# Attention scores formed a second time, transposed, in a post-norm decoder layer with routed experts

## The diff under test

Scores are formed twice. `qk` is as before, and `cm` now takes only the negated maximum, two heads in one reduction for each kind of attention. `sh` transposes these maxima, and VectorE adds them to a spare row of the transposed queries, which meets a row of ones in the keys; the mask sits in a second spare row of the keys. `tk` then forms the scores transposed, keys on partitions, already less their maximum, and `ex` takes one exponential for two heads straight into the form that `pv` needs. `ct`, `st`, `sm`, `cn`, `sn` and `pr` are gone. The sums of the probabilities come from columns of ones in the values, so `pv` keeps the two heads of each pair apart, and VectorE brings rows and sums together. The six banks of scores are three pairs, rotated over the visits of `qk` and `tk`; all other stages share two banks up to the last visit. The copies of `av`, `ax`, `cx`, `sx` and `ck` go from VectorE to ScalarE. ORDER is a new list. Cut to its core:

```diff
+        def out_place(n):
+
+            if n < TAIL:
+                return 6 + n % RO
+            return (4, 6 + TAIL % RO, 6 + (TAIL + 1) % RO)[(n - TAIL) % 3]
+
+        def pairs_of(v):
+
+            return (0, 2, 1)[v % PAIRS], (1, 0, 2)[v % PAIRS]
+
+        def visit_read(v, half):
+
+            stage, i = VISITED[v]
+            return (negmax_ready, MAXED["cm", 2 * i + half] + 1) if stage == "qk" else (probs_ready, EXPED["ex", 2 * i + half] + 1)
+
+        def kinds_of(i):
+
+            return range(0 if i < GROUPS else 1, 2 if i >= LAG else 1)
...
             def out_slot(n):
-                if n >= RO:
-                    pe.wait_ge(out_free, n - RO + 1)
-                return out_bank[n % RO]
-
-            def pt_slot(n):
-                if n >= RP:
-                    pe.wait_ge(*pt_read(n - RP))
-                return pt_bank[n % RP]
+                if n == TAIL:
+                    pe.wait_ge(*visit_read(len(VISITED) - 1, 1))
+                    pe.wait_ge(*visit_read(len(VISITED) - 2, 1))
+                elif n >= RO:
+                    pe.wait_ge(*out_slot_read(n - RO if n < TAIL else n - 3))
+                return bank[out_place(n)]
+
+            def score_strips(v):
+
+                if v >= 1:
+                    pe.wait_ge(*visit_read(v - 1, 0))
+                if v >= 2:
+                    pe.wait_ge(*visit_read(v - 2, 1))
+                return [scores[:, pairs_of(v)[j // 2], j % 2] for j in range(HG)]
 
...
+                elif stage == "sh":
+                    pe.wait_ge(negmax_ready, MAXED["cm", 4 * i + 3] + 1)
+                    dst = out_slot(slot)
+                    for kind, h in halves(i):
+                        last = nc.tensor.transpose(dst[:, kind * S:(kind + 1) * S], negmax[0:S, i % 2, kind], ident[0:S, 0:S])
+                    last.then_inc(out_full, 1)
+                elif stage == "tk":
+                    pe.wait_ge(*out_read("sh", i // 2))
+                    strips = score_strips(VISIT[stage, i])
+                    if i < GROUPS:
+                        u, g, m, p = group(i)
+                        for c in range(KC):
+                            for j in range(HG):
+                                at = slice(32 * j, 32 * j + 32)
+                                last = mm(strips[j][0:KP, c * S:(c + 1) * S], keysT[at, u % 2, m, p, c * KP:(c + 1) * KP], qz[at, 0, u % 2, m, p],
+                                          start=True, stop=True)
+                    if i >= LAG:
+                        u, g, m, p = group(i - LAG)
+                        for j in range(HG):
+                            at = slice(32 * j, 32 * j + 32)
+                            last = mm(strips[j][0:S, EXP_AT:EXP_AT + S], KTs[at, u % 2, m, p], qz[at, 1, u % 2, m, p], start=True, stop=True)
+                    last.then_inc(score_full, 1)
                 elif stage == "pv":
+                    pe.wait_ge(probs_ready, EXPED["ex", 4 * i + 3] + 1)
                     dst = out_slot(slot)
-                    for kind, h, at in halves(i):
+                    for kind, h in halves(i):
                         u, m = divmod(h, C)
-                        kc, kp, probsT = (KC, KP, probsTC) if kind == "c" else (1, S, probsTS)
-                        pe.wait_ge(pt_free, COPIED[kind + "t", kc * (2 * h + 1) + kc - 1] + 1)
-                        pe.wait_ge(out_free, OUT["cv", KC * u + KC - 1] + 1 if kind == "c" else OUT["sv", u] + 1)
-                        v = values[0:KP, u % 2] if kind == "c" else vrows[0:S, u % 2:u % 2 + 1]
+                        blocks, kp, v = (range(KC), KP, values[0:KP, u % 2]) if kind == 0 else ((KC,), S, vrows[0:S, u % 2:u % 2 + 1])
+                        pe.wait_ge(*out_read(*(("cv", KC * u + KC - 1) if kind == 0 else ("sv", u))))
                         for p in range(2):
-                            for c in range(kc):
+                            at = (2 * kind + p) * S
+                            for c, b in enumerate(blocks):
                                 for j in range(HG):
                                     cols = ((m * HG + j) * 3 + p) * HD
-
                                     last = mm(dst[32 * j:32 * j + 32, at:at + S], v[:, c, cols:cols + 32],
-                                              probsT[0:kp, (2 * h + p) % RT, c, j * S:(j + 1) * S],
-                                              start=p == 0 and c == 0, stop=p == 1 and c == kc - 1)
+                                              probsT[0:kp, b, (2 * i + p) % RT, j], start=c == 0, stop=c == len(blocks) - 1)
                     last.then_inc(out_full, 1)
...
+                        last = v.scalar_tensor_tensor(qz[:, 1, i % 2, m], src[:, m * S:(m + 1) * S].unsqueeze(1).to_broadcast([128, 2, S]),
+                                                      col("sqb", m), qmask[:, :].unsqueeze(2).to_broadcast([128, 2, S]), ALU.add, ALU.mult)
+                    last.then_inc(dve_read, 1)
+                    src = full(slot + 1)[:, 0:C * S].rearrange("p (c s) -> p c s", c=C)
+                    for p in range(2):
+                        last = v.scalar_tensor_tensor(KTs[:, i % 2, :, p], src, hmask[:, p:p + 1],
+                                                      k_bias[:, 1, :, p:p + 1].to_broadcast([128, C, S]), ALU.mult, ALU.add)
+                    last.then_inc(dve_read, 1)
...
+                elif stage == "sh":
+                    src = full(slot)[:, 0:2 * S].rearrange("p (k s) -> p k s", k=2)
+                    ks = slice(halves(i)[0][0], halves(i)[-1][0] + 1)
+                    for p in range(2):
+                        to = qz[:, ks, i // C % 2, i % C, p]
+                        last = v.scalar_tensor_tensor(to, src[:, ks], hmask[:, 1 - p:2 - p], to, ALU.mult, ALU.add)
+                    last.then_inc(dve_read, 1)
                 elif stage == "pv":
-                    src = full(slot)
-                    dve.wait_ge(pt_free, COPIED["pr", i] + 1)
-                    for kind, h, at in halves(i):
-                        u, m = divmod(h, C)
-                        been_used(kind + "y", u - 1)
-                        last = v.tensor_tensor((OTc if kind == "c" else OTs)[:, 0, m], src[:, at:at + S], recipsT[:, i % 2, at:at + S], ALU.mult)
-                    last.then_inc(out_free, 1)
-                elif stage in ("cn", "sn"):
-                    u, m = divmod(i, C)
-                    dve.wait_ge(probs_ready, all_probs(kind, 2 * i + 1))
-                    of_heads = sums[kind][0:S, u, m * HB:(m + 1) * HB]
-                    v.reciprocal(of_heads, of_heads).then_inc(recips_ready, 1)
+                    src = full(slot)[:, 0:4 * S].rearrange("p (k h s) -> p k h s", k=2, h=2)
+                    ks = slice(halves(i)[0][0], halves(i)[-1][0] + 1)
+                    dve.wait_ge(lower_ready, i + 1)
+                    if i:
+                        dve.wait_ge(heads_ready, i)
+                    link(v.scalar_tensor_tensor(row_sums[:, ks], src[:, ks, 1], hmask[:, 0:1], lower_heads[:, i % 2, ks, 0], ALU.mult, ALU.add))
+                    v.scalar_tensor_tensor(head_rows[:, ks], src[:, ks, 0], hmask[:, 0:1], lower_heads[:, i % 2, ks, 1], ALU.mult, ALU.add)\
+                        .then_inc(dve_read, 1)
+                    linked()
+                    link(v.stream_shuffle(head_sums[:, ks], row_sums[:, ks], SWAPPED))
+                    linked()
+                    link(v.reciprocal(head_sums[:, ks], head_sums[:, ks]))
+                    for kind, h in halves(i):
+                        been_used("cs"[kind] + "y", h // C - 1)
+                    linked()
+                    dve.wait_ge(*out_read(stage, i))
+                    v.tensor_tensor(OT[:, ks, i % C], head_rows[:, ks], head_sums[:, ks], ALU.mult).then_inc(heads_ready, 1)
                 elif stage in ("ay", "cy", "sy"):
                     k = open_norm(stage, i)
...
                 elif stage == "cm":
-                    n, j = divmod(i, HG)
-                    u, g, m, p = group(n)
-                    at = g * HG + j
-                    if at == 0:
-                        dve.wait_ge(mask_in[u % 2], 16 * (u // 2 + 1))
-                    if j == 0 and n >= 2:
-                        dve.wait_ge(pt_full, PT["ct", KC * (n - 1) - 1] + 1)
-                    dve.wait_ge(score_full, SCORED["qk", n] + 1)
-
-                    v.tensor_tensor_reduce(out=probsC[0:S, i % (2 * HG)], in0=score_bank[j][0:S, 0:KX], in1=masks[0:S, u % 2],
-                                           scale=-1.0, scalar=3.0e38, op0=ALU.add, op1=ALU.min,
-                                           accum_out=negmax["c"][0:S, u, at:at + 1]).then_inc(scores_masked, 1)
-                elif stage == "sm":
-                    u, g, m, p = group(i)
-                    dve.wait_ge(score_full, SCORED["qk", i + LAG] + 1)
-                    v.tensor_reduce(negmax["s"][0:S, u, g * HG:(g + 1) * HG],
```

(169 more changed lines are left out.)

275 lines of the change are left out of this document (103 added, 172 removed), and 27 rows, old and new, of the table ORDER.

## The program it belongs to

```python
x = layernorm(x + attn1(x))                    # one head of 256
# x-attention: 16 heads of 16, 375 context tokens, mask added to the scores
ca = mha(x, ctx, mask, ...)                    # softmax(q k^T / 4 + mask) v
h  = self_output(ca, x, ...)                   # projection, residual, norm with gain and shift
sa = mha(h, h, None, ...)                      # 16 heads, 112 keys
h  = self_output(sa, h, ...)
h  = self_output(gelu(h @ fi_w + fi_b), h, ...)
x  = layernorm(x + h)
# 8 experts, each token to the one of highest centroid score
x  = layernorm(x + experts(x))
```

## Where the time went without the edit

| | before |
|---|---|
| time, median of 3 runs (lowest to highest) | 390.45 us (389.74 to 390.95) |
| span of the profiled execution | 392.0 us |
| TensorE busy | 378.6 us (97%) |
| TensorE weight load busy | 321.0 us (82%) |
| VectorE busy | 255.9 us (65%) |
| ScalarE busy | 245.1 us (63%) |
| ScalarE copies of transposed probabilities, L1331 | 128 of 543 ns, 65.3 us |
| ScalarE exponentials of self scores, L1322 | 128 of 358 ns, 43.7 us, and 26.7 us of accumulator reads |
| accumulator reads of L1064 on VectorE | 10.6 us |
| VectorE, query scaling, L957, 224 columns | 32 of 442 ns |
| VectorE work of L971, L989, L995, L1030, L1040, L1046 | 3.4 + 7.5 + 6.1 + 3.0 + 11.0 + 9.7 = 40.7 us |
| chain of waits, share of TensorE | 85% |

### One profiled run, no edit

One profiled execution on the slowest core, in us unless ns is written; L12 is line 12 of the kernel. 1 busy time (PEld: TensorE's weight loads), 2 busy tenths in 40 slices (PEclk: granted clock), 3 DMA queues, 4 the chain that ended last, 5 costly groups with the idle time before them and its releaser, 6 DMA issues.

```text
span 392.0 us, 10254 instructions
## 1 busy us (share of the span) xinstructions
PE 378.6 (97%) x3630; PEld 321.0 (82%) x3630; DVE 255.9 (65%) x883; ACT 245.1 (63%) x821; POOL 128.2 (33%) x257
## 2 busy tenths in 40 slices
PE   8999999999999999999999999999999999989992
PEld 8876887888878888888888888878889998979671
DVE  5468787788767778688687944555868765224431
ACT  1107767998887988998989899599422252222230
POOL 5231315115024032133130404314646456622331
PEclk9999999999999999999999999999999999989997
DMA  7981170200403112052000003783000459999100
GB/s 214 305 268 41 26 215 35 85 2 1 125 1 85 43 41 79 18 215 95 14 2 3 13 3 129 316 321 133 16 25 29 150 173 391 424 424 421 63 14 32
DMA packets 14278, 48.89 MB, mean 125 GB/s; under 512 B 2048, under 2 KB 8672, under 8 KB 12304
## 3 DMA queue, kind: packets, MB, share of 16 engines
q1 hardware_dynamic: 12256, 35.58, 26.9%
q0 software_dynamic: 1824, 12.35, 7.7%
q10 hardware_dynamic: 144, 0.26, 0.2%
HBM read 41.44 MB, written 4.91 MB: 118 GB/s over the span
## 4 chain that ended last, share of the span: by engine, by line
PE 85%; ACT 6%; DMA 5%; DVE 2%; issue 1%; POOL 1%; POOLq 0%; DVEq 0%; ACTq 0%
PE bank_pt L711 14%; PE bank_out L546 12%; PE bank_scores L695 7%; PE bank_out L733 6%; PE bank_out L571 6%; PE bank_out L532 6%; PE bank_out L539 5%; PE bank_out L757 5%; PE bank_scores L560 5%; DMA arena<-x_slots 5%; PE bank_pt L747 4%; PE bank_out L600 3%; ACT arena L1322 2%; PE bank_scores L701 2%; ACT L1322 1%
## 5 line engine op out<-in xcount | busy, mean ns | idle before, releaser
L1311 ACT ACTIVATE arena<-arena,negmaxc 112x375 f32<-112x375 f32 x128 | 77.1, 607 | 19.4 <-DVE negmaxc L1064 19.0
L1064 DVE CUSTOM_DVE_ANT_0 arena<-bank_scores,arena 112x375 f32<-112x375 f32 x128 | 65.6, 541 | 17.2 <-PE bank_scores L701 12.1
L1331 ACT ACTIVATE arena<-bank_pt 125x448 f32<-125x448 f32 (+1 forms) x128 | 65.3, 543 | 15.3 <-PE bank_pt L711 11.2
L711 PE MATMUL bank_pt<-ident,arena 112*125 112x112 f32 (+1 forms) x512 | 70.0, 271 | 0.0
L711 PEld LDWEIGHTS bank_pt<-ident,arena 112*125 112x125 f32 (+1 forms) x512 | 62.8, 175 | 7.1 <-issue 0.9
L546 PE MATMUL bank_out<-arena 128*112 128x256 f32 (+1 forms) x224 | 57.8, 383 | 0.0
L1322 ACT ACTIVATE arena<-bank_scores,negmaxs 112x112 f32<-112x112 f32 x128 | 43.7, 358 | 1.1 <-DVE negmaxs L1070 0.3
L1377 ACT ACTIVATE arena<-bank_scores,consts 128x128 f32<-128x128 f32 x64 | 18.2, 369 | 40.1 <-PE bank_scores L560 40.1
L546 PEld LDWEIGHTS bank_out<-arena 128*112 128x112 f32 (+1 forms) x224 | 37.0, 181 | 7.2 <-issue 1.8
L1432 POOL TENSOR_TENSOR vareps<-meanvar,scal 112x1 f32<-112x1 f32 (+1 forms) x47 | 9.4, 200 | 99.8 <-DVE meanvar L935 91.8
L560 PE MATMUL bank_scores<-arena 128*128 128x128 f32 x256 | 30.4, 276 | 0.9 <-issue 0.9
(11 more groups left out here) (193 smaller groups left out, 660.2 us busy)
## 6 DMA issues: line engine op xcount, KB each, us to landing
arena<-moe SPq DMA_DIRECT2D x8, 2048.0 KB, 11.4
arena<-ctxT SPq DMA_DIRECT2D x8, 375.0 KB, 3.7
arena<-mask SPq DMA_DIRECT2D x8, 164.1 KB, 3.4
x_slots<-arena SPq DMA_DIRECT2D x8, 130.0 KB, 2.4
arena<-x_slots SPq DMA_DIRECT2D x8, 130.0 KB, 5.7
arena<-weights SPq DMA_DIRECT2D x2, 512.0 KB, 6.9
arena<-rows SPq DMA_DIRECT2D x1, 1024.0 KB, 13.6
arena<-weights SPq DMA_DIRECT2D x1, 1024.0 KB, 6.2
```

Source lines behind the costliest of these rows:

```text
L711: last = nc.tensor.transpose(dst[0:kp, j * S:(j + 1) * S], probs[0:S, (n % 2) * HG + j, c * kp:(c + 1) * kp], ident[0:S, 0:S])
L1064: v.tensor_tensor_reduce(out=probsC[0:S, i % (2 * HG)], in0=score_bank[j][0:S, 0:KX], in1=masks[0:S, u % 2], scale=-1.0, scalar=3.0e38, op ...
L1311: a.activation(probsC[0:S, i % (2 * HG)], probsC[0:S, i % (2 * HG)], ACT.Exp, bias=negmax["c"][0:S, u, at:at + 1], scale=-1.0, accum_out=s ...
L1331: a.activation(probsT[0:kp, n % RT, c], pt_bank[PT[stage, i] % RP][0:kp, 0:HG * S], ACT.Copy).then_inc(pt_free, 1)
```

## A guess before measuring

The prediction took TensorE to bound the kernel: about 16 us less work there turns 390 into 374 us, and 4 us charged for waits on two banks makes 378 us, range 366 to 391.

## Measured

The kernel now needs 8.9% more time.

The changed kernel takes 424.87 us (median; 422.83 to 428.14) against 390.38 us for the kernel before on the same chip: the ratio is 1.0895, 95% interval 1.0846 to 1.0943. It is slower by 34.5 us. The profiled execution has a span of 423.3 us, where the one before had 392.0.

A forecast was written before the change was run, and what follows sets the result against it.

The forecast's parts named there:

- The chance of slower: Whole kernel: chance 0.17 that the change makes it slower, against 0.78 for faster by over 0.3%.
- ScalarE did leave the race: ScalarE: 128 exponentials at 607 ns and 128 copies at 543 ns go, 80 wide exponentials come, so it loses most load.
- The gain of 16 us on TensorE: TensorE's own work: transposes removed less transposed scores added, about 16 us saved, 390 becoming 374 us.
- the 512 transposes of probabilities: TensorE, L711: 70.0 us busy removed by the change, taken as 64 to 70 us after overlap.
- the 1,024 small score matmuls: TensorE: transposed scores added, 32 partitions with 112 columns, priced from L701 at 47 to 52 us.
- The step that failed: TensorE waiting on the two banks left for projections, small transposes and first FFN layer: charged 4 us.
- strongest counter-case: VectorE, long maxima ahead of reads of the two banks, paces TensorE: 0.14 us at some 160 fills, 22 us; 396 us.
- A second term: VectorE's total busy time after the change: near 265 us, over 80% busy in the middle.
- The heads' product with its sums: VectorE: work on the heads' product and its sums, 20 times five operations, about 38 us.
- The maxima: VectorE: L1064, its accumulator reads and L1070 (96 us) become 128 reductions at 614 ns, about 84 us.
- the shift: VectorE: 40 added operations of up to 224 columns at some 440 ns, 18 us.
- the estimate from L701 of the kernel before: TensorE: price per transposed score instruction, from 256 of L701's at 50 ns each and weight loads at 47 ns each.

## Afterwards

### Why the prediction was wrong

The forecast was 378 us, 366 to 391; measured were 424.9 us against 390.4, slower by 9%. The chance of slower had been given as 0.17.

What held: TensorE bounded the kernel before, and its work did shrink. ScalarE did leave the race, 245 to 158 us. The gain of 16 us on TensorE was near, partly by luck. Counted from start to start, with each line at the pace of its undisturbed runs (the 30th percentile), the 512 transposes of probabilities, priced at 64 to 70 us, were worth 53.2 us, and the 1,024 small score matmuls that replaced them, priced at 47 to 52 us, take 34.0 us. The two prices were some 14 and 15 us too high, and the errors cancel. These two make 19.2 us less; other lines ran 6.6 us longer, so over all lines the work fell by 12.6 us.

The step that failed: "With only two banks left for projections, small transposes and the first FFN layer, TensorE will at times wait until one is emptied: I charge 4 us." More waits for the banks of scores stood at nothing. TensorE's waits at the handing over of banks (from the last matmul of one fill to the first of the next, beyond the usual distance) rose from 11.1 to 41.0 us, by 30 us. That is the main cause of the slower kernel. 20.2 of the 41.0 us end with the reader of one of the two banks and 10.0 with the reader of a pair of score banks; the others end otherwise, mostly with an operand. The PSUM banks are too few for readers that come as late as these, and both parts count:

- The kernel before was given three banks in place of four for all but its scores, from the end of the first attention on, and nothing else was changed. It took 422.4 us for 390.6, with the same busy time of VectorE and ScalarE. TensorE's waits rose by 29 us, nearly all of them waits for a reader of these banks. Each bank then has 78 fills in 235 us, one every 3.0 us; in the changed kernel each of the two has 110 fills in 309 us, one every 2.8 us. So a want of banks costs as much as was lost, without any more load.
- With four banks for all stages but the scores in the changed kernel, the waits for their readers fell from 20.2 to 0.4 us; but the scores then had two pairs for their 80 visits, and their waits rose from 13 to 79 us, the time to 481.8 us. In this order of stages all eight banks were in need: the change doubled the visits of the scores.
- With VectorE relieved of 73 us (maxima over the first 32 keys, and a constant in place of the reciprocal) the changed kernel took 407.9 us. So 17 of the 34.5 us went with VectorE's load, which makes the readers late. The other 17 stay, with VectorE and ScalarE less busy than before the change.

The prediction did name the two banks in its strongest counter-case: a wait of 0.14 us at each of some 160 fills, 22 us, with VectorE as the pacer, and 396 us. The 22 us are near the 20.2 us measured on these banks. What it left out are the waits on the score pairs, the clock and the expert part, and VectorE's load was half of the matter.

A second term was mis-sized. VectorE was put near 265 us, though the terms given for it add up to 259, and it took 289.6 us. The heads' product with its sums, "20 times five, about 38 us", took 54.7. The scaling of queries and self keys, for which no change was counted, takes 23.4 us where it took 15.9. The maxima (78.1 us for 84) and the shift (14.1 for 18) came out lower; the rest is mostly overlap, since the rows of the kernel before add up to 34 us more than its busy time and those of the changed kernel to 21 us more. The reciprocal takes 1.55 us at 224 columns and 25.5 us in all; an ordinary operation of that size takes 0.39 us. With a constant written in its place the kernel gained 14.5 us, the largest gain from a single relief. With the same division only moved later in VectorE's order it lost 18 us: the waits of the output projections for it rose from 5 to 17 us, and about 10 us are a lower clock. The load of the maxima mattered much less: 53 us of them were worth 9 us.

The sum, by the two profiled executions (423.3 less 392.0, 31.3 us): work −12.6; handing over +29.9; +5.9 from TensorE's clock (19.7 us at 1.2 GHz of 2.4 where there had been 7.9, and half of that time is lost); +6.0 from waits for the tokens of an expert's tile (7.9 us for 1.9). That makes 29, and 2 us are not accounted for. The first two terms shift by 2 to 3 us with what is counted as undisturbed. The clock was granted at 0.87 between 280 and 320 us, 10.2 us of it at 1.2 GHz from 284 us on, after several short waits at 280 to 283 us; the kernel before stayed at 1.00 until 350 us. Why is not settled: the kernel before with three banks waited as much and kept its full clock until its last microseconds. In the expert part VectorE stands idle for the tokens' DMA, 19.3 us where it had been 15.0; why that takes longer was not tried.

Also open is the share of the order. Both ORDER lists are written for their own banks, and the kernel before with three banks runs one written for four. A list that suits fewer banks may lose less than 32 us; that was not tried.

The Trainium skill, in "TensorEngine Tiling (Array Packing)", section "PSUM Bottleneck", says that packing matmuls speeds up TensorE but not the emptying of PSUM, which may then become the limit. The traces agree in kind: 12.6 us less work on TensorE, and 30 us more of waits for banks. The Trainium skill, in "PSUM — Partial Sum Buffer", section "Terms", has eight banks for each partition, and no two engines on the same bank and quadrant (32 partitions) at once. Here a fill of 224 columns has a bank to itself until it is read; no run tried to put two fills into one bank.

### What to carry to other kernels

In a kernel whose first engine is at 97%, count PSUM banks as a resource of their own: number of fills, times how long each is held (from its first matmul to the end of its read), over the number of banks. Here that was 475 us of holding on two banks, 238 us for each, within the 309 us that only two were in use: 77%. The kernel before was at 59% with four banks in the same sense, from the end of its first attention on, and TensorE waited some 4 us there in all; cut to three banks it was at 65% and lost 32 us. So these three kernels give no safe share; they show that the loss can begin well below a full one. Before work is moved from an engine that is not the limit, ask what it does to the banks: 88 us less on ScalarE did not pay, and a second pass of scores through PSUM, with two banks left for the rest, cost more in waits than it saved in transposes. And look up the one slow instruction of a new chain in order (a reciprocal over 224 columns) before summing it by count.

### What the hardware showed that was not expected

- A VectorE reciprocal over 128x224 float32 took 1.55 us and one over 128x112 took 0.85 us, where a tensor_tensor of the wider shape took 0.39 us and a shuffle 0.40 us. The Trainium skill, "VectorE: DVE Perf Modes", section "First, the fixed hardware budget", has it as an iterative division with a repeat count of 8. The trace agrees in kind: it is the slowest operation of its size here, by a factor of four.
- Scores on 32 partitions with 112 columns start every 32 ns (24.7 us for 768 instructions, start to start), where the estimate from L701 of the kernel before was 47 to 50 ns. Weight loads of 32x125 take 24.0 us for the 768, 31 ns each, so the 47 ns per load that the estimate had as a floor was not one. The eight of a run of L701 start about 30 ns apart too; the step to the next line adds some 0.19 us, there once for eight instructions and here once for 24.
- The changed kernel's clock fell to half for 10.2 us at 284 us. The kernel before on three banks had as much waiting in all (40.3 us for 41.0), and its clock did not fall before 415 us.
